# X projection with its 96 rows on the partitions and block-matrix mean squares

## The diff under test

The X projection is computed with its 96 rows on the partitions and 512 tokens along the free axis. ScalarE squares it; a 96 x 96 matrix with 1/64 or 1/16 in its three diagonal blocks, built by GpSimd in the setup, gives the mean squares by one matmul; ScalarE takes logarithm and exponential; one VectorE instruction multiplies the projection, the norm weight and the inverse root. The reductions, the copies and the transposes go. The wait of the list of PSUM uses and the places of the parts in the steps follow.

```diff
@@ -43,7 +43,7 @@
 RING_A, RING_H, RING_C, RING_P = 4, 4, 4, 4
 
 WEIGHTS = 16 * 21
-POOL_SETUP, DVE_SETUP = 21, 19
+POOL_SETUP, DVE_SETUP = 26, 19
 IDENT, MODS_A, GATES = 2, 2, 9
 
 
...
@@ -131,15 +131,14 @@
         PAD = K - 1 + S
         xpad = part(H * GB * PAD).rearrange("p (h b t) -> p h b t", h=H, b=GB)
         conv = part(H * GT).rearrange("p (h b t) -> p h b t", h=H, b=GB)
-        proj_sq = part(TG * XP).rearrange("p (t c) -> p t c", t=TG)
-        proj = part(TG * XP).rearrange("p (t c) -> p t c", t=TG)
-        dtc = part(TG * XP).rearrange("p (t c) -> p t c", t=TG)
+        proj_sq, proj_rs = part(GT), part(GT)
         dtn_t = part(GT)
         soft = part(H * GT).rearrange("p (h t) -> p h t", h=H)
         relu = part(H * GT).rearrange("p (h t) -> p h t", h=H)
 
         stats_a, mv_a = sb("stats_a", [P, TG, 6]), sb("mv_a", [P, 3, TG])
-        rstd_a, proj_ms, proj_rs = sb("rstd_a", [P, TG]), sb("proj_ms", [P, 3, TG]), sb("proj_rs", [P, 3, TG])
+        rstd_a = sb("rstd_a", [P, TG])
+        parts = sb("parts", [XP, XP])
         h_t = sb("h_t", [P, 2, GT])
         dt = sb("dt", [P, 2, H, GT])
         NKEEP = 2 * H * GT
@@ -211,7 +210,7 @@
 
 
         A_FREED = [("a_h", 1, 1), ("a_ln", 1, 1), ("a_xpad", 2, 1), ("a_xpad", 2, 2), ("a_zs", 2, 1), ("a_zs", 2, 2),
-                   ("a_proj_copy", 1, 1), ("a_dtnt", 1, 1), ("a_relu", 2, 1), ("a_relu", 2, 2)]
+                   ("a_dtnt", 1, 1), ("a_proj_ln", 1, 1), ("a_relu", 2, 1), ("a_relu", 2, 2)]
         C_FREED = [("c_sq", 1, 1), ("c_ln", 1, 1)]
         for k in range(1, FC + 1):
             C_FREED += [("c_silu", FC, k), ("c_prod", FC, k)]
@@ -234,7 +233,7 @@
             eng.wait_ge(s[f"{chain}{i % 2}_full"], j * in_group + i // 2 + 1)
 
 
-        A_XNT, A_SSQ, A_X, A_Z, A_PROJ, A_DTT, A_DT = 0, 1, 2, 4, 6, 7, 8
+        A_XNT, A_SSQ, A_X, A_Z, A_PROJ, A_PMS, A_DT = 0, 1, 2, 4, 6, 7, 8
 
         C_OUT, C_SSQ, C_FFN, C_DOWN, C_OGT, C_N2T, C_BACK, C_SHARED_FFN = (
             0, 1, 2, 10, 11, 12, 13, 14)
@@ -437,6 +436,14 @@
             setup(pool.tensor_scalar(region[:, :], iota_j[:, 0:NE], float(REG), None, ALU.mult))
             setup(pool.tensor_copy(base[:, :], region[:, :]))
             setup(pool.tensor_scalar(rev[:, :], iota_j[:, 0:NE], -1.0, float(NE), ALU.mult, ALU.add))
+            setup(pool.memset(parts[:, :], 0.0))
+            setup(pool.memset(parts[0:R, 0:R], 1.0 / R))
+            setup(pool.memset(parts[R:XP, R:XP], 1.0 / NS))
+
+            setup(pool.affine_select(out=parts[R:XP, R:R + NS], in_=parts[R:XP, R:R + NS], compare_op=ALU.is_ge, fill=0.0,
+                                     base=NS - 1, pattern=[[0, NS]], channel_multiplier=-1))
+            setup(pool.affine_select(out=parts[R:XP, R + NS:XP], in_=parts[R:XP, R + NS:XP], compare_op=ALU.is_ge, fill=0.0,
+                                     base=-NS, pattern=[[0, NS]], channel_multiplier=1))
             assert count[0] == POOL_SETUP
 
             def product(g, n, last):
@@ -557,19 +564,14 @@
             def a_proj(j, q):
                 pe.wait_ge(s["a_silu"], j + 1)
                 w = a_take(A_PROJ, j)
-                for t in range(TG):
-                    for h in range(H):
-                        last = mm(w[:, t * XP:(t + 1) * XP], xs_[:, q, h, t * P:(t + 1) * P], w_xp[:, h, :],
-                                  start=(h == 0), stop=(h == H - 1))
+                for h in range(H):
+                    last = mm(w[0:XP, :], w_xp[:, h, :], xs_[:, q, h, :], start=(h == 0), stop=(h == H - 1))
                 last.then_inc(s["a0_full"], 1)
 
-            def a_dtbc_t(j):
+            def a_pms(j):
                 apart(pe)
-                pe.wait_ge(s["a_dtn"], j + 1)
-                w = a_take(A_DTT, j)
-                for t in range(TG):
-                    last = pe.transpose(w[0:XP, t * P:(t + 1) * P], dtc[:, t, :], ident[:, :])
-                last.then_inc(s["a1_full"], 1)
+                pe.wait_ge(s["a_proj_sq"], j + 1)
+                mm(a_take(A_PMS, j)[0:XP, :], parts[:, :], proj_sq[0:XP, :], start=True, stop=True).then_inc(s["a1_full"], 1)
 
             def a_dt(j):
                 pe.wait_ge(s["a_dtnt"], j + 1)
@@ -712,9 +714,9 @@
                 elif n == 7:
                     c(c_dense, 1, 2), c(c_dense, 0, 3), total(2), c(c_dense, 1, 3)
                 elif n == 8:
-                    a(a_proj, qa), c(c_down), total(2)
+                    a(a_proj, qa), c(c_down), a(a_pms), total(2)
                 elif n == 9:
-                    c(c_ogt), a(a_dtbc_t), total(2)
+                    c(c_ogt), total(2)
                 elif n == 10:
                     a(a_dt), total(2)
                 elif n == 11:
@@ -889,22 +891,16 @@
                 f(xs_[:, q, :, :].rearrange("p h t -> p (h t)"), conv.rearrange("p h b t -> p (h b t)"), ACT.Silu)\
                     .then_inc(s["a_silu"], 1)
 
-            def a_proj_copy(j):
+            def a_proj_sq(j):
                 filled(act, "a", A_FREED, A_PROJ, j)
-                w = AW[0][:, 0:TG * XP].rearrange("p (t c) -> p t c", t=TG)
-                f(proj_sq, w, ACT.Square)
-                f(proj, w, ACT.Copy).then_inc(s["a_proj_copy"], 1)
+                f(proj_sq[0:XP, :], AW[0][0:XP, :], ACT.Square).then_inc(s["a_proj_sq"], 1)
 
             def a_proj_rs(j):
-                act.wait_ge(s["a_proj_ms"], j + 1)
-                f(proj_rs[:, 0, :], proj_ms[:, 0, :], ACT.Ln, scale=1.0 / R, bias=eps_rms[:, :])
-                link_a(f(proj_rs[:, 1:3, :], proj_ms[:, 1:3, :], ACT.Ln, scale=1.0 / NS, bias=eps_rms[:, :]))
-                f(proj_rs[:, :, :], proj_rs[:, :, :], ACT.Exp, scale=-0.5).then_inc(s["a_proj_rs"], 1)
-
-            def a_transposed(j, q):
-                filled(act, "a", A_FREED, A_DTT, j)
-                positive(act, s["bc_rows_out"], 16 * j)
-                f(dtn_t[0:XP, :], AW[1][0:XP, :], ACT.Copy, scale=row_scale[:, :]).then_inc(s["a_dtnt"], 1)
+                filled(act, "a", A_FREED, A_PMS, j)
+                positive(act, s["a_dtnt"], j)
+                f(proj_rs[0:XP, :], AW[1][0:XP, :], ACT.Ln, bias=eps_rms[0:XP, :]).then_inc(s["a_proj_ln"], 1)
+                act.wait_ge(s["a_proj_ln"], j + 1)
+                f(proj_rs[0:XP, :], proj_rs[0:XP, :], ACT.Exp, scale=-0.5).then_inc(s["a_proj_rs"], 1)
 
             def a_soft_parts(j):
 
@@ -1030,9 +1026,9 @@
                     a(a_silu_x, qa), c(c_silu_, 3)
                     act.preload_act_table_set(EXP_LN)
                 elif n == 8:
-                    da(9), a(a_proj_copy), a(a_proj_rs), da(10)
+                    da(9), a(a_proj_sq), da(10)
                 elif n == 9:
-                    c(c_scale), a(a_transposed, qa), da(11)
+                    c(c_scale), a(a_proj_rs), da(11)
                 elif n == 10:
                     da(12), c(c_rstd), a(a_soft_parts), c(normalised, n2, mv_c, rstd_c, "c", "c_n2")
                 elif n == 11:
@@ -1171,22 +1167,13 @@
                     else:
                         last.then_inc(s["a_conv"], 1)
 
-            def a_ms(j):
-                dve.wait_ge(s["a_proj_copy"], j + 1)
-                dve.tensor_reduce(proj_ms[:, 0, :], proj_sq[:, :, 0:R], AX, ALU.add)
-                dve.tensor_reduce(proj_ms[:, 1:3, :].rearrange("p s t -> p t s"),
-                                  proj_sq[:, :, R:XP].rearrange("p t (s n) -> p t s n", s=2), AX, ALU.add)\
-                    .then_inc(s["a_proj_ms"], 1)
-
             def a_parts(j):
 
+                filled(dve, "a", A_FREED, A_PROJ, j)
                 dve.wait_ge(s["a_proj_rs"], j + 1)
-                dve.tensor_tensor(dtc[:, :, R:XP].rearrange("p t (s n) -> p t s n", s=2),
-                                  proj[:, :, R:XP].rearrange("p t (s n) -> p t s n", s=2),
-                                  proj_rs[:, 1:3, :].rearrange("p s t -> p t s").unsqueeze(3)
-                                  .broadcast_to([P, TG, 2, NS]), ALU.mult)
-                dve.tensor_tensor(dtc[:, :, 0:R], proj[:, :, 0:R], proj_rs[:, 0, :].unsqueeze(2).broadcast_to([P, TG, R]),
-                                  ALU.mult).then_inc(s["a_dtn"], 1)
+                positive(dve, s["bc_rows_out"], 16 * j)
+                dve.scalar_tensor_tensor(dtn_t[0:XP, :], AW[0][0:XP, :], row_scale[:, :], proj_rs[0:XP, :], ALU.mult, ALU.mult)\
+                    .then_inc(s["a_dtnt"], 1)
 
             def a_u(j, q):
                 dve.wait_ge(s["a_soft"], j + 1)
@@ -1313,8 +1300,6 @@
                     scan_input(g, q, n)
                 if n in (6, 7):
                     c(c_dense_product, 2 * (n - 6))
-                elif n == 8:
-                    a(a_ms)
                 elif n in (13, 14):
                     if n == 13 and not has_scan:
                         c(c_slots)
@@ -1335,10 +1320,8 @@
                     c(c_dense_product, 1), a(a_conv, (1, 2))
                 elif n == 7:
                     c(c_dense_product, 3)
-                elif n == 8:
-                    a(a_parts)
```

(4 more changed lines are left out.)

## What the kernel has to compute

```python
def _rms(x, w):
    return x * jax.lax.rsqrt(jnp.mean(x * x, axis=-1, keepdims=True) + EPS) * w
...
x = silu(conv(x) + conv_b)                 # (tokens, 256)
proj = x @ x_proj_w                        # (tokens, 96)
dt_raw = proj[..., :64]
B_raw  = proj[..., 64:80]
C_raw  = proj[..., 80:]
dt = softplus(_rms(dt_raw, dt_ln_w) @ dt_proj_w + dt_proj_b)
Bm = _rms(B_raw, b_ln_w)
Cm = _rms(C_raw, c_ln_w)
def step(hstate, ins):                     # over the tokens, 16 states a channel
    x_t, dt_t, B_t, C_t = ins
    dA = exp(dt_t[..., None] * A)
    hstate = hstate * dA + (dt_t * x_t)[..., None] * B_t[:, None, :]
    y_t = einsum('bdn,bn->bd', hstate, C_t)
    return hstate, y_t
...
```

## Baseline

| | |
|---|---|
| median of three runs | 853.6 us |
| profiled execution, its own time | 855.75 us |
| span of that execution | 854.0 us |
| TensorE busy | 695.0 us (81%) |
| VectorE busy | 671.4 us (79%) |
| ScalarE busy | 498.1 us (58%) |
| GpSimd busy | 400.6 us (47%) |
| granted TensorE clock, mean | 0.94 |

### Profiler output for the unedited kernel

How to read it: one execution, slowest core, us unless ns; L and a number is a source line. 1 busy time by engine, 2 the same in 40 slices (tenths; PEclk the granted TensorE clock), 3 DMA queues, 4 the chain that set the end, 5 groups by cost and what they waited for, 6 DMA issues and landing times.

```text
span 854.0 us, 9938 instructions
## 1 busy us (share of the span) xinstructions
PE 695.0 (81%) x2798; PEld 390.6 (46%) x2798; DVE 671.4 (79%) x774; ACT 498.1 (58%) x988; POOL 400.6 (47%) x273
## 2 busy tenths in 40 slices
PE   4737669879987998898799879878978663999990
PEld 2413224435443443444344344434333233999990
DVE  4389999999999999899989999998994542333335
ACT  4587657777677767678765777764442331333320
POOL 2035554566456545645664474556545022344331
PEclk9759979999999999999999999999999976999995
DMA  7344544345343533534454455335452204777757
GB/s 207 69 125 112 138 121 118 92 114 149 97 123 110 137 98 115 135 103 122 108 139 99 126 116 131 95 112 141 122 151 85 74 15 147 230 224 218 219 187 203
DMA packets 78709, 111.66 MB, mean 131 GB/s; under 512 B 8064, under 2 KB 31824, under 8 KB 78656
## 3 DMA queue, kind: packets, MB, share of 16 engines
q1 hardware_dynamic: 76128, 105.82, 45.9%
q0 software_dynamic: 2528, 5.20, 1.7%
HBM read 100.82 MB, written 10.18 MB: 130 GB/s over the span
## 4 chain that ended last, share of the span: by engine, by line
PE 32%; DVE 26%; ACT 16%; SPq 10%; issue 8%; POOL 4%; DMA 3%; DVEq 0%; POOLq 0%; ACTq 0%
DVE hs L1297 11%; PE bank L674 9%; PE bank L595 8%; DVE bx L1288 7%; ACT da L987 6%; SPq L367 4%; PE bank L660 3%; POOL hc L449 3%; PE bank L554 2%; SPq L378 2%; SPq L364 2%; PE bank L584 2%; SPq L381 2%; PE bank L668 1%; ACT tmp_c L846 1%
## 5 line engine op out<-in xcount | busy, mean ns | idle before, releaser
L449 POOL TENSOR_TENSOR hc<-hs,bcs 128x1024 f32<-128x1024 f32 x128 | 301.4, 2355 | 284.1 <-DVE bx L1288 265.5
L1297 DVE TENSOR_TENSOR_SCAN hs<-da,bx 128x1024 f32<-128x1024 f32 x128 | 292.3, 2284 | 3.2
L674 PE MATMUL bank<-hc,ident 128*128 128x512 f32 x512 | 249.3, 616 | 44.4 <-POOL hc L449 44.4
L674 PEld LDWEIGHTS bank<-hc,ident 128*128 128x128 f32 x512 | 94.8, 193 | 175.6 <-issue 103.8
L987 ACT ACTIVATE da<-dt,neg_a 128x510 f32<-128x510 f32 x256 | 163.1, 708 | 10.4 <-DVE dt L1193 6.2
L1288 DVE TENSOR_TENSOR bx<-keep,bcs 128x1024 f32<-128x1024 f32 x128 | 157.9, 1233 | 5.8 <-DVE hs L1297 0.5
L1407 DVE TENSOR_TENSOR da<-da,bank 128x512 f32<-128x512 f32 x39 | 26.8, 687 | 78.5 <-PE bank L763 78.5
L943 ACT ACTIVATE act_c<-bank 128x512 f32<-128x512 f32 x64 | 38.1, 596 | 80.2 <-PE bank L595 80.1
L763 PE MATMUL bank<-hs,a_or_experts 128*128 128x128 f32 x624 | 77.5, 278 | 0.0
L763 PEld LDWEIGHTS bank<-hs,a_or_experts 128*128 128x128 f32 x624 | 74.3, 195 | 0.0
L459 POOL DMA_INDIRECT xs_rows<-h_tok,slot x32 | 39.3, 1227 | 68.5 <-DVE slot L1263 42.0
(11 more groups left out here) (205 smaller groups left out, 912.8 us busy)
## 6 DMA issues: line engine op xcount, KB each, us to landing
bcs<-bc_rows SPq DMA_DIRECT2D x128, 512.0 KB, 4.8
a_or_experts<-in_L_ffn_W SPq DMA_DIRECT2D x86, 256.0 KB, 3.0
hs<-xs_rows SPq DMA_DIRECT2D x39, 64.5 KB
x_all<-in_L_attn_hidden_states SPq DMA_DIRECT2D x8, 256.0 KB, 5.0
keep<-ys_rows SPq DMA_DIRECT2D x8, 256.0 KB, 5.2
out<-x_all SPq DMA_DIRECT2D x8, 256.0 KB, 3.5
sh_rows<-sh_stage SPq DMA_DIRECT2D x7, 256.0 KB, 5.2
keep<-sh_rows SPq DMA_DIRECT2D x7, 256.0 KB, 4.0
```

What stands on the lines that cost most here:

```text
L449: pool.tensor_tensor(hc[:, n % RING_P], hs[:, n % RING_H], bcs[:, n % RING_C, 1].unsqueeze(1).broadcast_to([P, H, GT]), ALU.mult)\
L674: last = mm(Y[h][:, :], ident[:, :], hc[:, n % RING_P, h, :], start=False, stop=(n == NS - 1))
L1297: dve.tensor_tensor_scan(hs[:, n % RING_H].rearrange("p h t -> p (h t)"), da[:, n % RING_A].rearrange("p h b t -> p (h b t)"), bx[:, :], 0 ...
```

## A guess before measuring

VectorE was taken to set the scan stage's time. From 853.6 us, a net 0.15 us a group, some 1 us over seven groups, and 0 ahead of the first scan gave 852.6 us, between 850.0 and 855.2.

## On the chip

Change in run time: -0.4%.

The changed kernel takes 850.6 us (median of 9 runs, 848.36 to 853.49) against 853.6 us before (9 runs, 852.24 to 855.04). The ratio is 0.996, 95% interval 0.9942 to 0.9977, so it is faster by 3.4 us, with 2.0 to 5.0 us as the interval (the medians differ by 3.0 us). The profiled executions have spans of 854.0 and 849.2 us. Runs of the changed kernel alone spread over 5.1 us, more than the difference, so the two traces are compared step by step.

What follows compares the result with a forecast made beforehand.

Steps and rivals of the forecast that it cites:

- the likeliest case: Whole kernel: no change by the 0.2% bound, at 852.6 us; chance 0.51, against 0.36 faster and 0.13 slower.
- VectorE sets the time there: Scan stage: work taken from VectorE's queue counts, what TensorE or ScalarE gain does not; gap from product to scan 0.03 us.
- The sum a group: Scan stage, each group: four small VectorE instructions out, some 0.9 us; one product in, 753 ns; net 0.15 us.
- over the seven groups that run beside a scan some 1 us: Scan stage: the net 0.15 us a group, taken over seven groups, gives some 1 us.
- The residual addition: Seven groups: its later transposition expected just hidden by the new product; if not, 0.5 us each, giving 857 us.
- the four transposes: Behind the down projection, feeding the residual addition: some 0.9 us later because the block matmul holds TensorE.
- the part ahead of the first scan: Serial path, projection to delta matmul, 8.32 us: broadcasts and TensorE's lower clock eat the gain; 0, give or take 1.5 us.
- The five setup instructions on GpSimd: Setup: five more GpSimd instructions should end before the weights arrive.

## Afterwards

### Why the prediction was right in its range, and in its mechanism for some half of the gain

The prediction was 852.6 us between 850.0 and 855.2 us, with no change beyond 0.2% as the likeliest case (chance 0.51, faster 0.36). Measured were 850.6 us against 853.6 us, a ratio of 0.996 (0.9942 to 0.9977), which is 3.4 us less. The range held it, 0.6 us from its lower end; the likeliest case did not come, and the gain is some three times the 1 us forecast. That the range held is in part luck, since only 1.3 to 1.8 us of the gain come from what the prediction put into its sum.

The main cause is VectorE's queue in the scan stage: it gives 1.3 to 1.8 of the 3.4 us, and no other part of the gain has a cause that the runs show. Four small instructions in steps 8 and 9 left it and one product came in. From one scan input's start to the next, step 8 went from about 4.50 to 3.65 us, step 9 from 5.70 to 6.36 us, and no wait further on gave it back. Over seven groups that is 1.8 us between the traces before and after, and 1.3 us between traces of the same two kernels with two extra matmuls a group on TensorE. Undoing part of it shows the same: with two reductions of the old shapes put back into the changed kernel, step 8 grew by 0.39 us, step 9 did not shrink for it, and the time rose to 852.7 us (2.0 us more, give or take 1.8 us). With the norms left out of the kernel before, step 8 fell to the same 3.65 us and the time by 6.2 us (2.7 to 9.7).

Point by point:

- That VectorE sets the time there, and that gaps between its product and its scan are what counts, was right.
- The sum a group, 0.9 us out and 0.75 us in, was near: 0.84 or 0.85 us and 0.66 us in groups 2 and 4 to 6, 0.18 us net against 0.15. The step that failed is the next one, "over the seven groups that run beside a scan some 1 us": the term was mis-sized, 1.3 to 1.8 us came. Group 0 has little beside the scan and gained 0.25 us in these steps; group 1 gained 0.26 to 0.67 us, the more where its reductions had waited for ScalarE.
- Not seen at all: three more places got shorter in both pairs of traces, by 1.05 to 1.08 us together, and not through VectorE's queue in steps 8 and 9. Step 13 of group 0 lost 0.36 to 0.38 us and step 4 of group 3 lost 0.26 us, since there GpSimd's product, which holds up one of VectorE, no longer starts late. That does not come from VectorE being earlier: with the norms left out of the kernel before, VectorE was earlier still, and these steps took 6.37 and 5.15 us as before; with two reductions put back into the changed kernel they took 6.00 and 4.90 us as in the changed one. Step 2 of group 0 lost 0.43 or 0.44 us, a late start of VectorE behind its own scan that came back with the two reductions. Why the engines start late at these places is not shown.
- The residual addition was feared to wait for the transposition behind the block matmul, which would have given 857 us. It does not, but by little. Counted from the start of step 8, the four transposes come 0.86 us later than before, as forecast (0.9 us). They take 0.60 us, and the addition starts at 236.91 us right behind the new product, which hides them by 0.06 us:

```profile
236.25 0.60 PE L619 MATMUL bank<-ident,act_c 128*128 128x128 f32 x4
```

- For the part ahead of the first scan 0 was forecast, give or take 1.5 us. Both kernels ended there took 58.83 and 58.12 us on the mean, 0.7 us apart, give or take 1.4 us. That is in keeping with the forecast, but it also leaves room for up to 2.1 us of the gain.
- The five setup instructions on GpSimd ended 1.13 us later (8.56 against 7.43 us), and the first product behind the weights still started earlier (17.69 against 18.04 us): hidden, as forecast.

What repeats in both pairs of traces (steps 8 and 9, the three other places, and 0.16 us more at step 13 of group 4) is 2.2 to 2.7 us, within the measured interval of 2.0 to 5.0 us. Whether there is more, and what it is, stays open. It can be the part ahead of the first scan: from the X projection to the delta matmul three profiles of the old form, with its norms, took 8.3, 9.95 and 9.95 us, and four of the changed form 10.1, 7.7, 6.1 and 7.6 us. It can also be chance, the clock at places where no run held it among the rest. In the pair of profiles before and after, one fall of TensorE's clock fewer made 1.70 us at step 1 of group 4. Such falls are not the reason for the gain: with two extra matmuls a group, which keep step 1 at 4.98 or 4.99 us in groups 3 to 7 of both kernels, the changed one was still 3.9 us faster, give or take 2.4 us.

### What to carry to other kernels

Where one engine's queue is packed, price a small instruction by the gap that it makes between its neighbours and not by its own length: two reductions of 0.42 and 0.28 us made a gap of 0.56 us, or 0.43 us where they had nothing to wait for. Fusing four small operations into one of full width is worth only the difference of those gaps (0.85 less 0.66 us here), so look next at where the remaining product could go, and at what the other engines do at the moment to which later work moves. When a change is worth less than the spread of runs, lay the steps of several traces side by side: what repeats to 0.02 us goes with the program, what does not is chance. Not all that repeats is the work that was cut, though: some 1 us here comes from late starts of engines at other places, and only runs that undo one part at a time tell the two apart.

### What the runs showed that was not expected

**A product of VectorE with both inputs in SBUF is held up by GpSimd's product.** Timelines of VectorE and GpSimd, kernel before, step 13 of group 0 and step 4 of group 3:

```profile
102.35 2.34 POOL L449 TENSOR_TENSOR hc<-hs,bcs 128x1024 f32<-128x1024 f32 x1 [1.68 <-DVE bx L1288]
104.04 1.73 DVE L1193 TENSOR_TENSOR dt<-a_or_experts 128x1024 f32<-128x1024 f32 x1
...
281.93 2.35 POOL L449 TENSOR_TENSOR hc<-hs,bcs 128x1024 f32<-128x1024 f32 x1 [1.60 <-DVE bx L1288]
283.89 1.48 DVE L1288 TENSOR_TENSOR bx<-keep,bcs 128x1024 f32<-128x1024 f32 x1
```

The changed kernel at the same two places:

```profile
102.58 2.34 POOL L456 TENSOR_TENSOR hc<-hs,bcs 128x1024 f32<-128x1024 f32 x1 [1.31 <-DVE bx L1275]
104.64 1.35 DVE L1180 TENSOR_TENSOR dt<-a_or_experts 128x1024 f32<-128x1024 f32 x1
...
281.02 2.35 POOL L456 TENSOR_TENSOR hc<-hs,bcs 128x1024 f32<-128x1024 f32 x1 [1.31 <-DVE bx L1275]
283.28 1.23 DVE L1275 TENSOR_TENSOR bx<-keep,bcs 128x1024 f32<-128x1024 f32 x1
```

GpSimd's products end at 104.69, 284.28 and 104.92 us. The VectorE instructions that started ahead of that end at 105.77, 285.37 and 105.99 us, 1.07 to 1.09 us later each time, whatever their start; the fourth starts 0.09 us ahead of GpSimd's end (283.37 us) and takes its usual 1.23 us. The Trainium skill, "SBUF — State Buffer", section "Who interferes with whom", says that a VectorE instruction with two SBUF inputs contends with a GpSimd instruction that reads SBUF, through a port pair that is an exclusive lock, and that issue order decides which of the two blocks. By that rule, the trace agrees for these products: the end of the blocked one follows the end of the other by a fixed 1.08 us. It does not agree for the scan, which also reads two tensors of SBUF: it runs beside GpSimd's product for over 2 us in most steps, the scan takes 2.27 to 2.29 us throughout, and GpSimd's product takes 2.33 to 2.37 us whether it overlaps a scan by over 2 us or by 0.8 us. Here the measurement decides.

**GpSimd's product starts late at three places of the kernel before.** GpSimd waits for VectorE's scan and for the scan input behind it, and then starts its product after 0.16 to 0.18 us at the places around. At the products of step 12 of group 0, step 2 of group 3 and step 8 of group 5, each 38 products behind the one before, it takes 0.45 to 0.55 us. The first two are the rows above, with a wait of 1.68 and 1.60 us where the changed kernel has 1.31 us. The same three places are late with the extra matmuls and with the norms left out, and none of them in the three profiles of the changed kernel, as it is, with the extra matmuls and with the two reductions. Between the two lies GpSimd's program, with five setup instructions more; that these make the difference is inferred and not shown.

**TensorE's clock goes with about half of the spread of runs.** Over 35 runs of the kernel before (847.65 to 859.26 us), the time falls as the mean granted clock rises, with a correlation of -0.70, so that about half of the variance goes with it. Behind a wait of 2.5 us for GpSimd the clock was granted at 1.2 GHz in some groups and stayed at 2.4 GHz in others, in the same program, and a group with the fall takes 1.7 us longer. Ahead of the first scan the same instructions from the projection to the delta matmul took 10.1, 7.7, 6.1 and 7.6 us in four profiles of the changed form, and of the six runs of the changed kernel ended ahead of the first scan the shortest took 56.48 us at a granted clock of 0.791, the two longest 59.30 us at 0.737 and 0.739. The Trainium skill, "TensorE: Matmul & The Clock Gate", section "What's actually happening", says that how many matmuls run at the lower clock at a kernel's start varies from run to run; these numbers agree. Two matmuls of 512 columns whose result nobody reads took the fall away from three groups of the kernel before, where another group got one. Its median was 850.15 us with them, against 853.75 us for 35 runs without, though the interval of that ratio reaches 1.0001 and its runs spread as widely (a standard deviation of 2.92 against 2.99 us).
